# An expert stage in regions rounded up to 128 rows: 36 bodies of two blocks with an expert each

## The chip, the core and the metric

The kernel runs on one core of a Trainium2 chip. The metric is device time in microseconds (us), lower is better: the median of three runs was 1806.62 us (1804.37 to 1808.27). TensorE multiplies (PE in the profile, with PEld for its weight loads), VectorE (DVE), ScalarE (ACT) and GpSimd (POOL) do elementwise work, and SyncE (SP) issues DMAs. Each engine has its own instruction stream, whose sequencer also executes register instructions; the profile marks the sequencer's instructions with a q (PEldq is TensorE's sequencer).

## What is computed

Sixteen sequences of 256 tokens (256 features) pass through a cross attention, a transformer layer whose feed-forward part is a mixture of eight experts, a patch stage and a quantised product. The stage that changes is the mixture. Each token goes to its two best experts, and each expert is a two-layer network:

```
gate_logits = nx @ gate_W
topk_vals, topk_idx = jax.lax.top_k(gate_logits, TOP_K)          # TOP_K = 2 of N_EXPERTS = 8
for e in range(N_EXPERTS):
    h = jax.nn.gelu(jnp.einsum('bsd,fd->bsf', nx, fc1_w[e]) + fc1_b[e], approximate=False)   # 256 -> 1024
    y = jnp.einsum('bsf,df->bsd', h, fc2_w[e]) + fc2_b[e]                                    # 1024 -> 256
    moe_out = moe_out + y * dense_gates[..., e:e + 1]
```

There are 4096 tokens and so 8192 token-expert pairs. The kernel computes a pair only for the two chosen experts.

## The kernel before

The attention phase (0 to about 1066 us) scatters each token's normalised row twice into a DRAM buffer `xs`, into the region of each chosen expert. The expert phase reads regions back in tiles, and the last phase gathers the results from `ys`.

**Tiles.** A tile is 256 rows (`SLOTS`) of one expert. How many rows an expert got is known only at run time, so each region is rounded up to whole tiles, and the number of tiles is fixed at the worst case, (8192 + 8*255) // 256 = 39 (`NTILE`, L30). All 39 are always computed. A tile's expert (`ex7`) and its first row (`row_u`) stand in a table that VectorE computes on one partition from the counts (L1327 to L1348, 17 steps on the semaphore `s_tab`). Rows past the end of a region are zeroed beforehand: `pad` (L1230) writes 256 rows of zeros for each expert, four from SyncE's queue and four from ScalarE's.

**One body per tile.** `tiles_loop` (L1200) gives every engine the same sequence: 3 peeled bodies, a hardware loop of two bodies a turn, 2 peeled bodies at the end. In a body, j being the tile:
- SyncE (`load_x`, L1247) reads the tile's row from the table into a register (`value_load`) and loads 256 KB into `xt`, one tile ahead.
- TensorE (`body`, L1415) reads the tile's expert into a register, waits for that expert's weights (`s_split`) and for its input (`s_nl`), and then does FC1: for each of 8 slices f of the hidden features 6 matmuls into the PSUM bank `hb[f % 4]` (two halves of the features times three products of high and low bf16 parts, L1426), each with 256 columns, one per row of the tile. The weights' addresses contain the expert's register. From slice 4 on, a slice waits until ScalarE has read the bank (`s_gelu`). Then `turn_tile` transposes the next tile (L1410), and FC2 makes for each block k of 128 rows one bias product (L1436) and 24 matmuls (L1441) with the hidden part as the stationary operand.
- ScalarE reads the expert, applies Gelu to each slice with that expert's bias column (L1304), splits the next tile's input (L1292), copies the two results out of PSUM (L1310) and issues the store (L1312).
- VectorE splits each hidden slice into a high and a low bf16 part (L1369, L1372; `s_lo`), and weighs the next tile (L1359, L1362).

**Weights.** Expert 0 is loaded and split by ScalarE and VectorE ahead of the loop. GpSimd loads and splits the other seven (`split_weights`, L1263), in 4 parts of 512 KB each, while the first bodies run.

Of the kernel before, what the change touches and what calls it, by code (L numbers as in the profile page):

```python
# [29 lines left out]
NTILE = (TOPK * B * S + E * (SLOTS - 1)) // SLOTS  # L30
REGION = B * S + SLOTS
# [1115 lines left out]
def expert_phase(nc, io, keep, sem):  # L1147
# [9 lines left out]
    FILLED, TABLE = 1, 17  # L1157
    PEEL, LAST = 3, 2
    with ExitStack() as ctx:
# [10 lines left out]
        ex, ex7, row = sb("ex", [1, NTILE]), sb("ex7", [1, NTILE], U32), sb("row", [1, NTILE])  # L1170
        row_u, pad_u = sb("row_u", [1, NTILE], U32), sb("pad_u", [1, E], U32)
        zeros = sb("zeros", [P, D])
# [3 lines left out]
        is_ex = nf[0:1].rearrange("p k s -> p (k s)")[:, 0:NTILE * (E + 1)].rearrange("p (n e) -> p n e", e=E + 1)  # L1176
        ended = is_ex[:, :, 0:E]
# [4 lines left out]
        yt = [sb(f"yt{n}", [P, ST, D]) for n in range(2)]  # L1182
        pt = ctx.enter_context(nc.psum_tensor("pt", [P, KD, SLOTS], F32))
# [5 lines left out]
        s_eg, s_tab = sem("gate_exp"), sem("tile_table")  # L1189
# [40 lines left out]
        def pad(eng, experts):  # L1230

            eng.wait_ge(s_zero, 1)
            eng.wait_ge(s_tab, FILLED)
            for e in experts:
                r = eng.value_load(pad_u[0:1, e:e + 1], min_val=e * REGION, max_val=e * REGION + B * S)
                eng.dma_start(rows_of(xs, r, SLOTS), zeros[:].unsqueeze(1).broadcast_to((P, ST, D))).then_inc(s_padded, 16)

        @block.sync
        def _(sp):
            for n, (src, _) in enumerate(weight_parts(0)):  # L1240
                sp.dma_start(as_part(first[n], n), src).then_inc(s_first[n], 16)
            sp.dma_start(b1[:], io["fc1b"]).then_inc(s_b1, 16)
            pad(sp, range(0, E // 2))
            sp.wait_ge(s_padded, 16 * E)
            sp.wait_ge(s_tab, TABLE)

            def load_x(j, n, h):  # L1247
                r = sp.value_load(row_u[0:1, bass.ds(j, 1)], min_val=0, max_val=NROWS - SLOTS)
                wait(sp, s_t, j - 1)
                sp.dma_start(xt[n][:], rows_of(xs, r, SLOTS)).then_inc(s_xt[n], 16)  # L1250

            tiles_loop(sp, load_x)
            sp.wait_ge(s_plug, 4)
            sp.dma_start(keep["plug_d"][:, :], keep["plug"][0:B, :]).then_inc(s_plug_out, 16)
            sp.wait_ge(s_plug_out, 16)
            for n in range(2):
                sp.wait_ge(s_out[n], 16 * ((NTILE + 1 - n) // 2))

        @block.gpsimd
        def _(pool):  # L1260
            pool.memset(zeros[:], 0.0).then_inc(s_zero, 1)
# [21 lines left out]
        def _(act):  # L1283
# [15 lines left out]
            def body(j, n, h):  # L1299
                e = act.value_load(ex7[0:1, bass.ds(j, 1)], min_val=0, max_val=E - 1)  # L1300
                for f in range(FT):
                    act.wait_ge(s_h, j * FT + f + 1)
                    wait(act, s_lo, j * FT + f + 1 - NH)
                    act.activation(hf[:, f % NH, :], hb[f % NH][:, 0:SLOTS], ACT.Gelu, bias=b1[:, bass.ds(e * FT + f, 1)]).then_inc(s_gelu, 1)  # L1304
                if not isinstance(j, int) or j + 1 < NTILE:
                    x_high(j + 1)
                wait(act, s_out[n], h * 16)
                for k in range(ST):
                    act.wait_ge(s_y, j * ST + k + 1)
                    act.activation(yt[n][:, k, :], yb[k][:, 0:D], ACT.Copy).then_inc(s_yt, 1)  # L1310
                act.wait_ge(s_yt, j * ST + ST)
                act.dma_start(rows_of(ys, j * SLOTS, SLOTS), yt[n][:]).then_inc(s_out[n], 16)  # L1312
# [4 lines left out]
        def _(v):  # L1317
            count = [0]

            def after(ins):  # L1320
# [9 lines left out]
            after(v.tensor_scalar(tiles_i[:], fill[:], float(SLOTS - 1), None, ALU.add))  # L1330
            after(v.tensor_single_scalar(tiles_i[:], tiles_i[:], SLOTS.bit_length() - 1, op=ALU.arith_shift_right))
# [4 lines left out]
            after(v.scalar_tensor_tensor(out=starts[:, 1:E + 1], in0=ends[:], scalar=-float(SLOTS), in1=cf[:, CF_REG + 1:CF_REG + E + 1],  # L1336
                                         op0=ALU.mult, op1=ALU.add))
# [3 lines left out]
            after(v.tensor_reduce(ex[:], ended, AX.X, ALU.add))  # L1341
            after(v.tensor_tensor(is_ex[:], cf[0:1, CF_IOTA:CF_IOTA + E + 1].unsqueeze(1).broadcast_to((1, NTILE, E + 1)),
                                  ex[:].unsqueeze(2).broadcast_to((1, NTILE, E + 1)), ALU.is_equal))
            after(v.tensor_tensor(is_ex[:], is_ex[:], starts[0:1, :].unsqueeze(1).broadcast_to((1, NTILE, E + 1)), ALU.mult))
            after(v.tensor_reduce(row[:], is_ex[:], AX.X, ALU.add))
            after(v.scalar_tensor_tensor(out=row[:], in0=number, scalar=float(SLOTS), in1=row[:], op0=ALU.mult, op1=ALU.add))
            after(v.tensor_copy(row_u[:], row[:]))
            after(v.tensor_scalar(ex7[:], ex[:], float(E - 1), None, ALU.min))  # L1348
# [44 lines left out]
            after(v.tensor_scalar(shift[:], tiles[:], float(SLOTS), -float(REGION), ALU.mult, ALU.add))  # L1393
# [7 lines left out]
        def _(pe):  # L1401
            ones, idf = cb[:, CB_ONE:CB_ONE + P], cf[:, CF_ID:CF_ID + P]

            def turn_tile(j, n, h):

                pe.wait_ge(s_xt[n], h * 16 + 16)
                wait(pe, s_nf, j)
                for k in range(KD):
                    for s in range(ST):
                        last = pe.transpose(pt[:, k, s * P:(s + 1) * P], xt[n][:, s, k * P:(k + 1) * P], idf)  # L1410
                last.then_inc(s_t, 1)

            pe.wait_ge(s_tab, TABLE)

            def body(j, n, h):  # L1415
                e = pe.value_load(ex7[0:1, bass.ds(j, 1)], min_val=0, max_val=E - 1)
                one = bass.ds(e, 1)
                pe.wait_ge(s_split, (e + 1) * (2 * PARTS))
# [13 lines left out]
                for k in range(ST):  # L1432
# [382 lines left out]
```

## Time and profile before

| | before |
|---|---|
| median of three runs | 1806.62 us |
| the profiled execution | 1804.86 us, its span 1803.1 us |
| granted TensorE clock, mean over the span | 0.873 |
| expert phase, from TensorE's first FC1 matmul to its last FC2 matmul | 462.9 us (1094.91 to 1557.82) |
| TensorE busy in it | 444.7 us |
| GpSimd, VectorE, ScalarE busy in it | 112.9, 277.1, 188.7 us |

The phase is a quarter of the span. Times in the views are counted from the span's start. A matmul's duration includes its way through the array, so what a matmul costs in a dense stream is read from the distance between starts, not from its duration.

### The profile page before, as it was taken

Reading aid. Unit: us, or ns where it says so; the run is one execution under the profiler, and the core shown is the slowest. Engines: PE = TensorE matmul, PEld = TensorE weight load, DVE = VectorE, ACT = ScalarE, POOL = GpSimd, SP = SyncE. Lnnn points to the kernel's source line nnn. Section 1 sums busy time; section 2 is a strip of 40 time slices with the busy share of each in tenths; the row PEclk is TensorE's granted clock in tenths of the full one; section 3 lists DMA queues with packets and bytes.
Section 4 is the critical chain, followed back from the end, with each engine's and each line's share of the span. In section 5 each row is a group of like instructions: output and inputs, shape, how many; then the busy total and the mean of one; then the engine's idle time right before and its main releaser. Section 6 shows DMA issues by size and latency. Waiting matters only on the chain. (4 is left out here: it accounts for less than half of the span.)

```text
span 1803.1 us, 40346 instructions
## 1 busy us (share of the span) xinstructions
PE 1478.6 (82%) x12368; PEld 954.0 (53%) x12385; DVE 1128.1 (63%) x2870; ACT 714.0 (40%) x1429; POOL 547.4 (30%) x669
## 2 busy tenths in 40 slices
PE   2788988898888888888889827999999999676674
PEld 1244444444444444444444416788788888554553
DVE  4577666666766776766665435666665555467775
ACT  1355444454445444445445213344334444222222
POOL 4222223233223322332322114444420000255553
PEclk9899887987898888879979557999999999877777
DMA  2200100010001000100000024333321111223221
GB/s 79 75 24 7 36 31 27 15 35 29 23 17 35 29 8 33 35 29 6 29 19 13 12 72 134 106 99 104 99 76 47 47 47 41 61 78 93 85 80 49
DMA packets 64493, 88.42 MB, mean 49 GB/s; under 512 B 7587, under 2 KB 52019, under 8 KB 64438
## 3 DMA queue, kind: packets, MB, share of 16 engines
q1 hardware_dynamic: 42566, 44.95, 8.1%
q0 software_dynamic: 10176, 31.47, 5.9%
q10 hardware_dynamic: 11696, 11.27, 1.8%
q8 instruction: 33, 0.54, 0.1%
q14 instruction: 22, 0.18, 0.0%
HBM read 56.70 MB, written 30.97 MB: 49 GB/s over the span
## 5 line engine op out<-in xcount | busy, mean ns | idle before, releaser
L443 ACT ACTIVATE prob<-s 128x512 f32<-128x512 f32 (+1 forms) x512 | 273.7, 543 | 363.7 <-PE s L864 198.2
L569 DVE TENSOR_REDUCE negm_x<-s 128x2 f32<-128x512 f32 x256 | 171.7, 686 | 107.7 <-PE s L834 106.7
L1369 DVE CAST hid_h<-hf 128x256 bf16<-128x256 f32 x312 | 111.1, 357 | 159.0 <-ACT hf L1304 156.6
L569 DVE TENSOR_REDUCE negm_c<-s 128x2 f32<-128x256 f32 (+1 forms) x256 | 139.3, 550 | 91.1 <-PE s L836 88.9
L1426 PE MATMUL hb<-nx_h,w_h 128*128 128x256 bf16 x624 | 171.7, 275 | 12.1 <-ACT hf L1304 8.9
L1441 PE MATMUL yb<-w_h,hid_h 128*128 x624 | 170.0, 272 | 8.8 <-DVE hid_l L1372 8.1
L1304 ACT ACTIVATE hf<-hb,b 128x256 f32<-128x256 f32 x312 | 135.8, 475 | 100.5 <-PE hb L1426 79.2
L1426 PE MATMUL hb<-nx_l,w_h 128*128 128x256 bf16 x624 | 171.4, 275 | 0.0
L1426 PE MATMUL hb<-nx_h,w_l 128*128 128x256 bf16 x624 | 171.4, 275 | 0.0
L1441 PE MATMUL yb<-w_h,hid_l 128*128 x624 | 170.0, 272 | 0.0
L1441 PE MATMUL yb<-w_l,hid_h 128*128 x624 | 170.0, 272 | 0.0
L834 PE MATMUL s<-kt_x,qt_x 52*128 52x256 bf16 x512 | 119.0, 325 | 16.5 <-DVE negm_x L569 13.8
L1372 DVE TENSOR_TENSOR hid_l<-hf,hid_h 128x256 bf16<-128x256 f32 x312 | 129.3, 424 | 0.0
L905 PE MATMUL tb<-wqkv,nxt 128*128 128x512 f32 (+1 forms) x256 | 113.5, 570 | 0.4 <-ACT nxt L465 0.4
L860 PE MATMUL s<-qt_x,kt_x 64*128 64x256 bf16 x512 | 100.8, 282 | 8.9 <-DVE qt_x L561 6.0
L864 PE MATMUL s<-qt_c,kt_c 64*128 64x128 bf16 x768 | 100.9, 248 | 6.7 <-DVE qt_c L561 6.7
L378 POOL DMA_INDIRECT xs<-xh,placeu x64 | 64.5, 1008 | 135.2 <-DVE place L706 120.6
L879 PE MATMUL ob<-prob,v_x 128*32 128x256 f32 x1024 | 89.9, 438 | 0.4 <-ACT prob L443 0.3
L836 PE MATMUL s<-kt_c,qt_c 52*128 52x128 bf16 x768 | 89.6, 226 | 0.0
L843 PE MATMUL s<-cb 128*128 128x256 bf16 x256 | 82.2, 321 | 4.2 <-ACT prob L443 2.6
L879 PE MATMUL ob<-prob,v_c 128*32 128x256 f32 (+1 forms) x1024 | 84.6, 411 | 0.0
L825 PE MATMUL s<-cb 128*128 128x256 bf16 x256 | 73.9, 289 | 10.1 <-DVE negm_c L569 6.3
(291 smaller groups left out, 3074.1 us busy)
## 6 DMA issues: line engine op xcount, KB each, us to landing
wf<-in_fc POOLq DMA_DIRECT2D x28, 512.0 KB, 4.3
xt<-xs SPq DMA_DIRECT2D x39, 256.0 KB, 2.7
ys<-yt ACTq DMA_DIRECT2D x39, 256.0 KB, 2.1
ctxb<-in_ctx SPq DMA_DIRECT2D x16, 512.0 KB, 3.7
res<-in_x SPq DMA_DIRECT2D x16, 256.0 KB, 2.8
u_d<-uo SPq DMA_DIRECT2D x16, 256.0 KB, 2.4
u<-u_d SPq DMA_DIRECT2D x16, 256.0 KB, 2.7
out<-out_t SPq DMA_DIRECT2D x16, 256.0 KB
```

Of the source, the lines that this page charges most:

```text
L443: act.activation(prob[:, n % NPT, :, lo:S], s2[n % 2][:, :, lo:S], ACT.Exp).then_inc(p_full, 1)
L569: v.tensor_reduce(negm[k][:, qq, h0:h0 + 3:2], s1[n % 2][:, :, 0:keys], AX.X, ALU.max, negate=True).then_inc(s1_free, 1)
L834: last = pe.matmul(out[:, j, :], q, kt[k][r0:r0 + 52, h // 2, :], start=True, stop=True)
L860: last = pe.matmul(out[:, j, :], key, qt[k][r0:r0 + HB, h // 2, :], start=True, stop=True)
L864: last = pe.matmul(out[:, j, qs_], key, qt[k][r0:r0 + HB, h // 2, qs_], start=False, stop=j == 1 and qq == QT - 1)
L879: last = pe.matmul(ob[32 * col:32 * col + 32, quad, lo:S], v1[k][:, kk, 4 * quad + col, :], prob[:, (2 * m + col % 2) % NPT, col // 2, lo: ...
L905: pe.matmul(out, lhs[:, k, tt * P:(tt + 1) * P], w[:, k, lo:lo + n], start=k == 0, stop=False)
L1304: act.activation(hf[:, f % NH, :], hb[f % NH][:, 0:SLOTS], ACT.Gelu, bias=b1[:, bass.ds(e * FT + f, 1)]).then_inc(s_gelu, 1)
L1369: v.tensor_copy(hid[0][:, f, :], hf[:, f % NH, :]).then_inc(s_hi, 1)
L1372: v.tensor_tensor(hid[1][:, f - 1, :], hf[:, (f - 1) % NH, :], hid[0][:, f - 1, :], ALU.subtract).then_inc(s_lo, 1)
L1426: last = pe.matmul(hb[f % NH][:, 0:SLOTS], w1[wp][:, one, k, f * P:(f + 1) * P].rearrange("p o f -> p (o f)"), nx[xp][:, k, :], start=i == ...
L1441: last = pe.matmul(out, hid[hp][:, f, k * P:(k + 1) * P], w2[wp][:, one, f, :].rearrange("p o d -> p (o d)"), start=False, stop=f == FT - ...
```

## The change

Regions are rounded up to 128 rows and not to 256. A body still has 256 rows, but as two blocks of 128, each with an expert of its own. The number of blocks is (8192 + 8*127) // 128 = 71, rounded up to 72, so there are 36 bodies. Every engine that uses the expert reads two registers a body: TensorE and ScalarE two experts, SyncE two rows (and it issues two loads of 128 KB). FC1 is done for each block by itself, with 128 columns a matmul and 96 matmuls a body where there were 48; FC2 has the same matmuls as before, with the second block's weights addressed by the second register. Gelu is done in two halves of 128 columns, with a bias each. The table is computed with a block on each partition (small operations on 128 x 8), turned by two transposes on TensorE and copied once. The padding writes 128 rows an expert; its zeros now lie in `yt[1]`, for which ScalarE waits once in body 1. Four bodies are peeled at the start instead of three. The attention phase zeroes 4 spare tiles instead of 7.

```diff
-NTILE = (TOPK * B * S + E * (SLOTS - 1)) // SLOTS
-REGION = B * S + SLOTS
+NSUB = -(-((TOPK * B * S + E * (P - 1)) // P) // ST) * ST
+NTILE = NSUB // ST
+REGION = B * S + P
...
-    PEEL, LAST = 3, 2
+    PEEL, LAST = 4, 2
...
+        zeros = yt[1][:, 0, :]
...
-                eng.dma_start(rows_of(xs, r, SLOTS), zeros[:].unsqueeze(1).broadcast_to((P, ST, D))).then_inc(s_padded, 16)
+                eng.dma_start(xs[bass.ds(r, P), :], zeros).then_inc(s_padded, 16)
...
             def load_x(j, n, h):
-                r = sp.value_load(row_u[0:1, bass.ds(j, 1)], min_val=0, max_val=NROWS - SLOTS)
+                r = [sp.value_load(table[0:1, 0, bass.ds(j * ST + k, 1)], min_val=0, max_val=NROWS - P) for k in range(ST)]
                 wait(sp, s_t, j - 1)
-                sp.dma_start(xt[n][:], rows_of(xs, r, SLOTS)).then_inc(s_xt[n], 16)
+                for k in range(ST):
+                    sp.dma_start(xt[n][:, k, :], xs[bass.ds(r[k], P), :]).then_inc(s_xt[n], 16)
...
             def body(j, n, h):
-                e = act.value_load(ex7[0:1, bass.ds(j, 1)], min_val=0, max_val=E - 1)
+                e = [act.value_load(table[0:1, 1, bass.ds(j * ST + k, 1)], min_val=0, max_val=E - 1) for k in range(ST)]
                 for f in range(FT):
                     act.wait_ge(s_h, j * FT + f + 1)
                     wait(act, s_lo, j * FT + f + 1 - NH)
-                    act.activation(hf[:, f % NH, :], hb[f % NH][:, 0:SLOTS], ACT.Gelu, bias=b1[:, bass.ds(e * FT + f, 1)]).then_inc(s_gelu, 1)
+                    for k in range(ST):
+                        last = act.activation(hf[:, f % NH, k * P:(k + 1) * P], hb[f % NH][:, k * P:(k + 1) * P], ACT.Gelu,
+                                              bias=b1[:, bass.ds(e[k] * FT + f, 1)])
+                    last.then_inc(s_gelu, 1)
...
+                if isinstance(j, int) and j == 1:
+                    act.wait_ge(s_padded, 16 * E)
...
-            number = cf[0:1, CF_IOTA:CF_IOTA + NTILE]
-            after(v.tensor_tensor(ended, number.unsqueeze(2).broadcast_to((1, NTILE, E)),
-                                  ends[0:1, :].unsqueeze(1).broadcast_to((1, NTILE, E)), ALU.is_ge))
...
+            number = cf[:, CF_ROW:CF_ROW + 1]
+            after(v.tensor_scalar(ended[:], ends[:], number, None, ALU.is_le))
...
+            v.wait_ge(s_turned, 1)
+            after(v.tensor_copy(table[:].rearrange("p c n -> p (c n)"), hb[0][0:1, 0:2 * P]))
...
+            pe.wait_ge(s_tab, COLUMN)
+            for c in range(2):
+                last = pe.transpose(hb[0][0:1, c * P:(c + 1) * P], col[:, c:c + 1], idf)
+            last.then_inc(s_turned, 1)
             pe.wait_ge(s_tab, TABLE)
 
             def body(j, n, h):
-                e = pe.value_load(ex7[0:1, bass.ds(j, 1)], min_val=0, max_val=E - 1)
-                one = bass.ds(e, 1)
-                pe.wait_ge(s_split, (e + 1) * (2 * PARTS))
+                e = [pe.value_load(table[0:1, 1, bass.ds(j * ST + k, 1)], min_val=0, max_val=E - 1) for k in range(ST)]
+                one = [bass.ds(e[k], 1) for k in range(ST)]
+                pe.wait_ge(s_split, (e[ST - 1] + 1) * (2 * PARTS))
...
                 for f in range(FT):
                     wait(pe, s_gelu, j * FT + f + 1 - NH)
-                    i = 0
-                    for k in range(KD):
-                        for wp, xp in ((0, 0), (0, 1), (1, 0)):
-                            last = pe.matmul(hb[f % NH][:, 0:SLOTS], w1[wp][:, one, k, f * P:(f + 1) * P].rearrange("p o f -> p (o f)"),
-                                             nx[xp][:, k, :], start=i == 0, stop=i == 3 * KD - 1)
-                            i += 1
+                    for s in range(ST):
+                        i = 0
+                        for k in range(KD):
+                            for wp, xp in ((0, 0), (0, 1), (1, 0)):
+                                last = pe.matmul(hb[f % NH][:, s * P:(s + 1) * P], w1[wp][:, one[s], k, f * P:(f + 1) * P].rearrange("p o f -> p (o f)"),
+                                                 nx[xp][:, k, s * P:(s + 1) * P], start=i == 0, stop=i == 3 * KD - 1)
+                                i += 1
                     last.then_inc(s_h, 1)
...
-                    pe.matmul(out, ones, rows[:, bass.ds(e * D + RW_FC2, D)], start=True, stop=False)
+                    pe.matmul(out, ones, rows[:, bass.ds(e[k] * D + RW_FC2, D)], start=True, stop=False)
...
-                                             w2[wp][:, one, f, :].rearrange("p o d -> p (o d)"), start=False, stop=f == FT - 1 and hp == 1)
+                                             w2[wp][:, one[k], f, :].rearrange("p o d -> p (o d)"), start=False, stop=f == FT - 1 and hp == 1)
```

## Rows read from the trace of the kernel before

**Rows 1.** Busy time by stretch of the expert phase: busy (x instructions), clock, DMA.
```profile
1094.91:1557.82 462.91, 444.70 (x3974) 385.30 (x3974) 277.14 (x752) 188.69 (x428) 112.85 (x80) 0.99 0.24 73
```

**Rows 2.** TensorE's waits, 1100 to 1558: total us, times, longest us.
```profile
PE hb L1426 <- ACT hf L1304: 8.9, 15, 0.9
PE yb L1441 <- DVE hid_l L1372: 8.1, 7, 1.4
```

**Rows 3.** Timeline of TensorE about 1420: start us, us, instruction.
```profile
1420.83 0.27 PE L1426 MATMUL hb<-nx_h,w_h 128*128 128x256 bf16 x1
1420.94 0.27 PE L1426 MATMUL hb<-nx_l,w_h 128*128 128x256 bf16 x1
```

**Rows 4.** Timeline of ScalarE over two body boundaries (brackets: idle before).
```profile
1421.03 0.38 ACT L1310 ACTIVATE yt<-yb 128x256 f32<-128x256 f32 x1 [2.35 <-PE yb L1441]
...
1423.56 2.70 ACT L1304 ACTIVATE hf<-hb,b 128x256 f32<-128x256 f32 x6 [2.14 <-PE hb L1426]
...
1432.89 0.38 ACT L1310 ACTIVATE yt<-yb 128x256 f32<-128x256 f32 x1 [2.34 <-PE yb L1441]
...
1434.75 2.70 ACT L1304 ACTIVATE hf<-hb,b 128x256 f32<-128x256 f32 x6 [1.47 <-PE hb L1426]
...
1446.61 2.71 ACT L1304 ACTIVATE hf<-hb,b 128x256 f32<-128x256 f32 x6 [2.14 <-PE hb L1426]
```

**Rows 5.** TensorE's sequencer by line: ns min/median/max, first and last start; at the load.
```profile
L1205 PEldq COMPARE_BRANCH  x1: 215/215/215, 1419.0 to 1419.0; - x1
...
L1416 PEldq FUSED_REGOPS  x2: 42/96/151, 1430.8 to 1431.2; - x2
...
L1418 PEldq FUSED_REGOPS  x1: 42/42/42, 1431.5 to 1431.5; - x1
```

**Rows 6.** The same view over FC1: slices 0 to 3, then 4 to 7.
```profile
L1426 PEldq FUSED_REGOPS  x8: 46/46/51, 1432.0 to 1433.8; - x8
L1426 PEldq ALU_OP  x8: 32/32/32, 1432.1 to 1434.0; - x8
...
L1426 PE MATMUL hb<-nx_h,w_h x6: 272/272/273, 1432.7 to 1434.3; 128*128 128x256 bf16 x6
...
L1426 PEldq FUSED_REGOPS  x8: 46/46/46, 1435.3 to 1437.3; - x8
L1426 PEldq ALU_OP  x8: 32/32/32, 1435.4 to 1437.4; - x8
```

**Rows 7.** The same view over FC2's first block.
```profile
L1441 PEldq ALU_OP  x16: 32/32/32, 1438.0 to 1440.1; - x16
...
L1435 PEldq EVENT_SEMAPHORE  x1: 51/51/51, 1440.4 to 1440.4; - x1
```

**Rows 8.** Matmuls of 128 columns with new weights each (attention), TensorE's timeline.
```profile
632.87 1.07 PE L791 MATMUL tb<-cb,ks_c 128*128 128x128 bf16 x16 [0.89 <-DVE v_c L623]
```

**Rows 9.** Matmuls of 8 columns with new weights each, the same view.
```profile
973.39 0.17 PE L946 MATMUL tb<-hot,cb 128*128 128x8 bf16 x1
973.42 0.17 PE L947 MATMUL tb<-hot,cb 128*128 128x8 bf16 x1
```

**Rows 10.** ScalarE's largest group by shape: xcount, busy us, mean ns, idle before.
```profile
L1304 ACT ACTIVATE hf<-hb,b 128x256 f32<-128x256 f32 x312 | 135.8, 475 | 100.5 <-PE hb L1426 79.2 <-DVE hid_l L1372 14.7
```

**Rows 11.** SyncE's DMA issues at the start of the phase, its timeline.
```profile
1075.84 5.17 SPq L1236 DMA_DIRECT2D xs<-zeros  x4
1087.53 5.29 SPq L1250 DMA_DIRECT2D xt<-xs  x3
```

**Rows 12.** GpSimd's second split of each weight part: durations, first and last start.
```profile
L1276 POOL TENSOR_TENSOR w_l<-wf,w_h x28: 2119/2132/2480, 1090.9 to 1332.3; 128x1024 f32 x24, 128x1024 bf16<-128x1024 f32 x4
```

**Rows 13.** Busy time by stretch, columns as in rows 1: two stretches of the attention.
```profile
230.20:240.40 10.20, 7.73 (x89) 5.37 (x83) 6.85 (x19) 4.45 (x8) 2.23 (x4) 1.00 0.01 2
240.40:250.70 10.30, 9.62 (x74) 3.70 (x75) 8.20 (x27) 4.77 (x13) 4.32 (x5) 0.50 0.25 79
```

**Rows 14.** FC1's line in the phase's first 6 us, at the lower clock (as rows 5).
```profile
L1426 PE MATMUL hb<-nx_l,w_h x9: 421/421/421, 1095.1 to 1100.2; 128*128 128x256 bf16 x9
```

More of the change, by code:

```diff
@@ L1156, in expert_phase @@
     PARTS = (KD * F + FT * D) // CHUNK
-    FILLED, TABLE = 1, 17
-    PEEL, LAST = 3, 2
+    FILLED, COLUMN, TABLE = 1, 16, 17
+    PEEL, LAST = 4, 2
     with ExitStack() as ctx:
@@ L1169, in expert_phase @@
         one8, shift = sb("one8", [P, E]), sb("shift", [P, E])
-        ex, ex7, row = sb("ex", [1, NTILE]), sb("ex7", [1, NTILE], U32), sb("row", [1, NTILE])
-        row_u, pad_u = sb("row_u", [1, NTILE], U32), sb("pad_u", [1, E], U32)
-        zeros = sb("zeros", [P, D])
+        ended, is_ex, ex, col = sb("ended", [P, E]), sb("is_ex", [P, E + 1]), sb("ex", [P, 1]), sb("col", [P, 2])
+        table, pad_u = sb("table", [1, 2, P], U32), sb("pad_u", [1, E], U32)
         s_plug, s_plug_out = sem("plug_steps"), sem("plug_stored")
@@ L1175, in expert_phase @@
         nf = sb("nf", [P, KD, SLOTS])
-        is_ex = nf[0:1].rearrange("p k s -> p (k s)")[:, 0:NTILE * (E + 1)].rearrange("p (n e) -> p n e", e=E + 1)
-        ended = is_ex[:, :, 0:E]
         move, moved = (nf[:, n, 0:B * TOPK * QT] for n in range(2))
@@ L1188, in expert_phase @@
         s_first, s_high0 = [sem(f"w_first{n}") for n in range(PARTS)], sem("w_first_high")
-        s_eg, s_tab = sem("gate_exp"), sem("tile_table")
+        s_eg, s_tab, s_turned = sem("gate_exp"), sem("tile_table"), sem("table_turned")
         s_xt, s_t, s_nf, s_nh, s_nl = [sem(f"x_tile{n}") for n in range(2)], sem("x_turned"), sem("x_weighed"), sem("x_high"), sem("x_low")
@@ L1260, in _ @@
         def _(pool):
-            pool.memset(zeros[:], 0.0).then_inc(s_zero, 1)
+            pool.memset(zeros, 0.0).then_inc(s_zero, 1)
             def split_weights(e):
@@ L1329, in _ @@
             after(v.tensor_tensor(fill[:], base[:], cf[:, CF_REG:CF_REG + E], ALU.subtract))
-            after(v.tensor_scalar(tiles_i[:], fill[:], float(SLOTS - 1), None, ALU.add))
-            after(v.tensor_single_scalar(tiles_i[:], tiles_i[:], SLOTS.bit_length() - 1, op=ALU.arith_shift_right))
+            after(v.tensor_scalar(tiles_i[:], fill[:], float(P - 1), None, ALU.add))
+            after(v.tensor_single_scalar(tiles_i[:], tiles_i[:], P.bit_length() - 1, op=ALU.arith_shift_right))
             after(v.tensor_copy(tiles[:], tiles_i[:]))
@@ L1335, in _ @@
             after(v.tensor_copy(starts[:, 0:1], cf[:, CF_REG:CF_REG + 1]))
-            after(v.scalar_tensor_tensor(out=starts[:, 1:E + 1], in0=ends[:], scalar=-float(SLOTS), in1=cf[:, CF_REG + 1:CF_REG + E + 1],
+            after(v.scalar_tensor_tensor(out=starts[:, 1:E + 1], in0=ends[:], scalar=-float(P), in1=cf[:, CF_REG + 1:CF_REG + E + 1],
                                          op0=ALU.mult, op1=ALU.add))
-            number = cf[0:1, CF_IOTA:CF_IOTA + NTILE]
-            after(v.tensor_tensor(ended, number.unsqueeze(2).broadcast_to((1, NTILE, E)),
-                                  ends[0:1, :].unsqueeze(1).broadcast_to((1, NTILE, E)), ALU.is_ge))
[L1341 to L1348, printed above, removed]
+            number = cf[:, CF_ROW:CF_ROW + 1]
+            after(v.tensor_scalar(ended[:], ends[:], number, None, ALU.is_le))
+            after(v.tensor_reduce(ex[:], ended[:], AX.X, ALU.add))
+            after(v.tensor_scalar(is_ex[:], cf[:, CF_IOTA:CF_IOTA + E + 1], ex[:, 0:1], None, ALU.is_equal))
+            after(v.tensor_tensor(is_ex[:], is_ex[:], starts[:], ALU.mult))
+            after(v.tensor_reduce(col[:, 0:1], is_ex[:], AX.X, ALU.add))
+            after(v.scalar_tensor_tensor(out=col[:, 0:1], in0=number, scalar=float(P), in1=col[:, 0:1], op0=ALU.mult, op1=ALU.add))
+            after(v.tensor_scalar(col[:, 1:2], ex[:], float(E - 1), None, ALU.min))
+            assert count[0] == COLUMN
+            v.wait_ge(s_turned, 1)
+            after(v.tensor_copy(table[:].rearrange("p c n -> p (c n)"), hb[0][0:1, 0:2 * P]))
             assert count[0] == TABLE
@@ L1392, in _ @@
             place = keep["place"][:].rearrange("p b n -> p (b n)")
-            after(v.tensor_scalar(shift[:], tiles[:], float(SLOTS), -float(REGION), ALU.mult, ALU.add))
+            after(v.tensor_scalar(shift[:], tiles[:], float(P), -float(REGION), ALU.mult, ALU.add))
             after(v.tensor_copy(moved, place))
@@ L1404, in turn_tile @@
             def turn_tile(j, n, h):
-                pe.wait_ge(s_xt[n], h * 16 + 16)
+                pe.wait_ge(s_xt[n], (h + 1) * (16 * ST))
                 wait(pe, s_nf, j)
```

## The prediction, made before the change was run

> **What bounds the kernel now.** I looked first at the stretch of the expert phase [rows 1]: TensorE is busy for 444.7 of 462.9 us, at a granted clock of 0.99, and the other engines for 61% or less. TensorE's waits in it [rows 2] are small: 8.9 us for Gelu and 8.1 us for VectorE's split. The timeline [rows 3] shows matmuls of 256 columns 0.109 us apart. A body has 48 of them in FC1, 50 in FC2 and 4 transposes, 102 x 0.109 = 11.1 us, and two bodies take 23.05 us (1423.56 to 1446.61) [rows 4]. So 39 bodies at 11.5 us are 449 us, and the waits of the first 20 bodies make up the rest of 462.9. Counted by columns, three bodies fewer would save 3 x 11.5 = 35 us.
>
> The next look decides: TensorE's sequencer. Busy shares leave register instructions out, but a line's own view lists them. In FC1 each group of three matmuls has two, one fused register operation and one addition, which make the addresses of the high and the low weights (8 and 8 for four slices of two groups each) [rows 6]; each slice has one more for the value it waits for. In the first four slices 17 steps from one register instruction to the next take 2.0 us (1432.0 to 1434.0), in the last four 18 take 2.1 us. In FC2's first block 19 (16 on this line, 4 more for waits) take 2.1 us [rows 7]. That is 0.11 to 0.12 us each, whether a matmul lies between or not; I take 0.115. An FC1 slice costs the sequencer 5 x 0.115 = 0.57 us and the array 6 x 0.109 = 0.65 us: today the sequencer is a little the faster. It starts FC1 at 1432.0 where the first matmul runs at 1432.7 [rows 6], so it is hidden.
>
> **The change part by part.** *Fewer bodies*: 36 instead of 39.
>
> *FC1 on the array*: 96 matmuls of 128 columns. Sixteen such, with new weights each, took 1.07 us [rows 8]. One alone lasts about 0.22 us (an estimate midway between 0.17 for 8 columns [rows 9] and 0.27 for 256 [rows 3]), so (1.07 - 0.22) / 15 = 0.057 us apart: 96 x 0.057 = 5.5 us, against 5.2 before. FC2 and the transposes stay at 54 x 0.109 = 5.9 us.
>
> *FC1 on the sequencer*: the group of three matmuls remains the unit in which an address is made, but there are four groups a slice instead of two. So a slice has 4 x 2 + 1 = 9 register instructions, 9 x 0.115 = 1.04 us, and FC1 8 x 1.04 = 8.3 us. The array needs 5.5. TensorE waits for its own sequencer.
>
> *The rest of the body on the sequencer*, for which no head start is left: the read of the expert and the set-up, 1430.8 to 1432.0 = 1.2 us, and a second read, 1430.8 to 1431.5 = 0.7 us [rows 5, 6]. From FC1's last address to FC2's first, less one instruction, 0.5 us; FC2's first block 1438.0 to 1440.4 = 2.4 us [rows 6, 7]. FC2's second block made no addresses before, since it took those of the first; with another expert it makes 17, 17 x 0.115 + 0.15 for a semaphore = 2.1 us. Sum: 1.2 + 0.7 + 8.3 + 0.5 + 2.4 + 2.1 = 15.2 us. Every second body also passes the loop's branch (0.215 [rows 5] and two register instructions, 0.4), so a loop body takes 15.4 us on average. A peeled one waits for constants and needs some 13 register instructions fewer: 13.7. Within FC2 the array (5.5 us) is slower than the sequencer (4.5), so it ends about 1 us behind and idles about 1 us at the next read. Nothing else of the old waits is left: Gelu is asked for at slice 4, now 4 us after FC1's start.
>
> *All bodies*: 30 x 15.4 + 6 x 13.7 = 544 us, counted from the first FC1 matmul to the last FC2 matmul (the first reads drop out, the last matmuls' lag comes in, both about 1.5 us). Before it was 462.9: **+81 us**.
>
> *Gelu in halves*: 16 operations a body instead of 8. One of 256 columns takes 0.475 us [rows 10]; a half takes between 0.24 and 0.475, I take 0.37 (nearer to the whole, as short operations are mostly fixed cost). ScalarE is then busy for some 7.5 of 15.4 us: hidden, 0. Its second read of 0.7 us falls between the last copy and Gelu, where FC1's first four slices cover it; without that cover it is the price in the first rival.
>
> *SyncE*: one read and one DMA issue more a body, queued ahead of nothing but the next load, one body ahead of use: 0. *ScalarE's wait for the padding* in body 1 stands ahead of that body's copies and store, and comes some 20 us after the padding has landed: 0. *Wait for the later expert's weights*: GpSimd makes 28 parts in 241 us [rows 12], 35 us an expert; the bodies use an expert in 4.4 x 15 = 66 us: 0. *Three writes of zeros fewer in the attention, the table in small steps with two transposes*: both lie beside longer work (the table ends 9 us ahead of the first load): 0.
>
> *Start*: the first load is issued at 1087.53, after the eight 256 KB writes of zeros, the last issued at 1081.0 [rows 11]. Half the bytes should land up to 3 us earlier; a second read and a second issue on SyncE give back 1.1. I take -1.5 (bounds -3 and +1). *First body*: it runs at the lower clock for its first 5 us, where 128 columns cost 5.1 / 48 = 0.106 us (24 matmuls of 256 columns in 5.1 us) [rows 14], more than the sequencer's 0.087: +1. *VectorE's splits beside GpSimd's work* in the first bodies can still end late at FC2's last slice: they cost 8.1 us in the old pace [rows 2], with 4 us more a body I take +2.
>
> Sum on the profiled execution: 81 - 1.5 + 1 + 2 = +82.5. Its time is 1804.86 us (span 1803.1), so 1887.4; the median of the runs lies 1.8 us above the profiled one. I predict **1888 us**.
>
> *Bounds of the unknown costs.* No row shows the new instruction stream. If a second block's group needed one register instruction and not two, each body loses 16 x 0.115 = 1.84 us and the time is 1888 - 36 x 1.84 = 1822. If addresses kept for FC2 had to be made again, 8 more instructions a block add 1.84: 1954. I hold to the count of before, since each group still addresses two weight tensors, and give each end half its way: 1855 to 1921.
>
> **The rivals.** *First, the sequencer keeps up, and the change is faster.* This would be so if register instructions ran beside each other once the array is not full. For it: today they never hold the array up. Against it: their distance is the same wherever the queue is free [rows 6, 7]. Then the array sets the body, with a new wait at FC1's fifth slice: ScalarE goes from its copy to Gelu in 2.53 or 1.86 us [rows 4], plus 0.7 for the second read and 0.62 for two halves, 3.85 or 3.2 us; the slice is due 4 x 0.68 - 0.2 = 2.5 us after the copy's start. With 0.1 for the signal that is 1.1 us a body: 5.5 + 5.9 + 1.1 = 12.5, and 36 x 12.5 = 450. Of the 13 us that the early bodies wait today I let half go into the new wait: 456.5, that is -6.4, and with the start -1.5: 1804.9 - 7.9 + 1.8 = **1799 us**. The point from which this rival decides is a body of (462.9 + 1.5) / 36 = 12.9 us, a group of three matmuls in 0.16 instead of 0.23 us.
>
> *Second, the weight load no longer hides under half a matmul.* Matmuls of 8 columns start 0.03 us apart [rows 9]; if that came on top, 96 x (0.057 + 0.03) = 8.4 us. If it alone acted, a body is 8.4 + 5.9 + 0.1 = 14.4 and the phase 36 x 14.4 + 3 = 521: **1863 us**. Against it: in rows 8 every matmul has new weights. The Trainium skill, "TensorE: Matmul & The Clock Gate", section "Back-to-back issue gap", says that a stream of weight loads and matmuls with 128 columns sustains about 81 ns a matmul. By that, as an estimate, FC1 would take 7.8 us and the time be some 20 us below this rival's. The row, at 57 ns, disagrees. With the sequencer at 87 ns a matmul neither figure would be seen.
>
> *Third, the clock falls as well.* After 10 us with TensorE busy for 7.73 of 10.2 us the clock fell to 0.50, from 2.4 to 1.2 GHz [rows 13]; with 0.057 of work in 0.087 us of FC1 and a pause of 1 us a body it might fall here. At that level matmuls of 128 columns need 0.106 us, so FC1 is dense again and the clock should return before FC2. If it stayed low through FC2 in every second body, that costs 18 x 5.5 = 99 us: **1987 us**. Against it: the phase held 1.00 through waits of up to 1.4 us [rows 1, 2].
>
> **How the numbers follow.** Forecast 73%, first rival 13% (of it 10 faster, 2 the same, 1 slower), second 6%, third 8%. The range takes in the bounds above and the second rival, and reaches part of the way to the third: 1840 to 1930. About 0.2% (4 us) is what a measurement of this kernel can tell from no change. Faster by more 10%, within it 2%, slower 88%.
>
> **What would show it.** Right: TensorE's sequencer has 32 fused operations and 32 additions a body in FC1's line and 72 reads in all; FC1's slices are 1.0 us apart with idle before a matmul that no semaphore explains; no wait of FC1 for Gelu is left; ScalarE's and VectorE's idle times grow; the body is 15.4 us. The first rival shows as slices 0.68 us apart and a wait for Gelu at the fifth. The second shows as matmuls evenly 0.085 apart in each group of three, with the sequencer ahead. The third shows as a clock well below 0.99. The prediction fails if the addresses take fewer register instructions than counted.

## The result, and the profile after

The changed kernel takes 1913.38 us (median of four runs, 1905.71 to 1920.0) against 1805.49 us for the kernel before in the same comparison (1799.35 to 1808.27): a ratio of 1.0585, 95% interval 1.0551 to 1.0619. That is slower, as forecast, and inside the range, but 25 us above the 1888 us that I named. The profiled execution is the slowest of the four, 1920.0 us with a span of 1918.3.

The stage by stretches, columns as in [rows 1]: the first four bodies, the loop bodies with GpSimd's splits beside them, the loop bodies after those, and the whole stage.

```profile
1098.42:1162.58 64.16, 57.87 (x601) 45.53 (x601) 37.86 (x76) 26.16 (x77) 28.33 (x23) 0.97 0.32 98
1162.58:1349.54 186.96, 162.76 (x1650) 122.03 (x1651) 101.57 (x209) 69.36 (x209) 77.61 (x59) 1.00 0.28 84
1365.36:1629.97 264.61, 245.36 (x2551) 192.31 (x2551) 112.52 (x323) 107.20 (x323) 0.00 (x0) 0.99 0.11 34
1098.42:1673.23 574.81, 522.46 (x5395) 404.53 (x5396) 279.91 (x696) 226.81 (x683) 105.95 (x81) 0.99 0.18 56
```

The stage went from 462.9 us [rows 1] to 574.8: +111.9 us, where the forecast had +81 and 3 more for the clock and the splits. The third line is 17 bodies: 264.61 / 17 = 15.57 us each (forecast 15.4). The second is 11 bodies: 17.0 us each on average (its last, with GpSimd already done, took 15.3). The first is the four peeled ones: 16.0 us (forecast 13.7). So the quiet body is nearly as forecast, and most of the miss lies where GpSimd works. The clock is as it was.

FC1 of one quiet body in the list of its line, TensorE's sequencer and its weight loads (durations in ns, then first and last start):

```profile
L1436 PEldq FUSED_REGOPS  x32: 46/46/56, 1552.2 to 1560.2; - x32
...
L1436 PEldq ALU_OP  x32: 32/32/32, 1552.4 to 1560.4; - x32
L1436 PEld LDWEIGHTS hb<-nx_h,w_l x32: 95/96/96, 1552.4 to 1560.4; 128*128 x32
```

And the start of the same FC1 on TensorE's timeline:

```profile
1552.34 0.23 PE L1436 MATMUL hb<-nx_h,w_h 128*128 128x128 bf16 x1 [1.40 <-issue]
1552.40 0.22 PE L1436 MATMUL hb<-nx_l,w_h 128*128 128x128 bf16 x1
1552.46 0.22 PE L1436 MATMUL hb<-nx_h,w_l 128*128 128x128 bf16 x1
1552.58 0.23 PE L1436 MATMUL hb<-nx_h,w_h 128*128 128x128 bf16 x1
...
1553.39 0.23 PE L1436 MATMUL hb<-nx_h,w_h 128*128 128x128 bf16 x1
```

32 fused operations and 32 additions stand where [rows 6] had 16 and 16. A group starts every 0.237 us: two matmuls follow at 0.06 us and then 0.12 us pass until the next. From slice to slice it is 1.05 us (1552.34 to 1553.39), forecast 1.04. Ahead of the body TensorE waits 1.40 us for "issue", that is, for no semaphore. Its waits over the whole stage say the same (columns as in [rows 2]); the wait of FC1 for Gelu in [rows 2] is gone:

```profile
PE hb L1436 <- issue: 38.6, 34, 1.6
PE yb L1451 <- DVE hid_l L1377: 11.8, 12, 1.7
```

Gelu in halves costs what I took, 365 ns (from the page's groups), and TensorE never waits for it:

```profile
L1305 ACT ACTIVATE hf<-hb,b 128x128 f32<-128x128 f32 x576 | 177.8, 365 | 172.8 <-PE hb L1436 169.3
```

Now the early bodies. VectorE's second split of each slice, first in the stretch with GpSimd, then without (min/median/max in ns):

```profile
L1377 DVE TENSOR_TENSOR hid_l<-hf,hid_h x120: 405/417/2344, 1103.2 to 1343.9; 128x256 bf16<-128x256 f32 x120
...
L1377 DVE TENSOR_TENSOR hid_l<-hf,hid_h x168: 415/418/421, 1352.9 to 1669.1; 128x256 bf16<-128x256 f32 x168
```

And the end of the body that began at 1179.89, on three timelines (VectorE, GpSimd, TensorE):

```profile
1189.84 2.68 DVE L1377 TENSOR_TENSOR hid_l<-hf,hid_h 128x256 bf16<-128x256 f32 x2
...
1190.02 2.22 POOL L1276 TENSOR_TENSOR w_l<-wf,w_h 128x1024 f32 x1 [0.24 <-POOL w_h L1273]
...
1191.30 0.27 PE L1451 MATMUL yb<-w_h,hid_l 128*128 x1
1192.65 0.27 PE L1451 MATMUL yb<-w_h,hid_h 128*128 x1 [1.08 <-DVE hid_l L1377]
```

GpSimd's split of a weight part starts at 1190.02 and ends at 1192.24. VectorE's last split of the body stays until just after that, 2.34 us instead of 0.42. TensorE needs it for FC2's last slice, and its sequencer stands at that wait with the second block's addresses and the next body's reads queued behind it: it makes no address from 1191.0 to 1192.6. In each of the ten loop bodies beside GpSimd it stands for 1.2 to 1.7 us at the wait for the last slice's split or for the one before. In every other body it is VectorE's copy of the last slice to `hid_h`, with the split before it queued behind, that GpSimd's split holds, as in the next one:

```profile
1206.90 2.21 DVE L1374 CAST hid_h<-hf 128x256 bf16<-128x256 f32 x1
```

### The profile page after: what moved, and what is told of

The parts are those of the page before. It is cut to its first block and busy times, and to the rows that moved or that the text cites. A ratio compares the mean times of both kernels' runs of the same rounds, so it can differ in the third digit from the quotient of the medians.

```text
span 1918.3 us, 45565 instructions
## 1 busy us (share of the span) xinstructions
PE 1560.8 (81%) x13792; PEld 974.0 (51%) x13809; DVE 1128.8 (59%) x2813; ACT 752.6 (39%) x1684; POOL 539.7 (28%) x669
## 5 line engine op out<-in xcount | busy, mean ns | idle before, releaser
L1436 PE MATMUL hb<-nx_h,w_h 128*128 128x128 bf16 x1152 | 262.8, 229 | 42.7 <-issue 38.6
L1436 PE MATMUL hb<-nx_l,w_h 128*128 128x128 bf16 x1152 | 253.5, 221 | 0.0
L1436 PE MATMUL hb<-nx_h,w_l 128*128 128x128 bf16 x1152 | 253.1, 221 | 0.0
L1305 ACT ACTIVATE hf<-hb,b 128x128 f32<-128x128 f32 x576 | 177.8, 365 | 172.8 <-PE hb L1436 169.3
L1436 PEld LDWEIGHTS hb<-nx_h,w_h 128*128 x1152 | 111.3, 97 | 128.2 <-issue 59.9
L1451 PE MATMUL yb<-w_h,hid_h 128*128 x576 | 156.9, 272 | 12.0 <-DVE hid_l L1377 11.8
L1451 PE MATMUL yb<-w_h,hid_l 128*128 x576 | 156.9, 272 | 0.0
L1451 PE MATMUL yb<-w_l,hid_h 128*128 x576 | 156.9, 272 | 0.0
L1436 PEld LDWEIGHTS hb<-nx_l,w_h 128*128 x1152 | 114.7, 100 | 0.0
L1436 PEld LDWEIGHTS hb<-nx_h,w_l 128*128 x1152 | 111.5, 97 | 1.3
```

The costliest lines, as they stand in the source:

```text
L1305: last = act.activation(hf[:, f % NH, k * P:(k + 1) * P], hb[f % NH][:, k * P:(k + 1) * P], ACT.Gelu, bias=b1[:, bass.ds(e[k] * FT + f, 1)])
L1436: last = pe.matmul(hb[f % NH][:, s * P:(s + 1) * P], w1[wp][:, one[s], k, f * P:(f + 1) * P].rearrange("p o f -> p (o f)"), nx[xp][:, k, s ...
L1451: last = pe.matmul(out, hid[hp][:, f, k * P:(k + 1) * P], w2[wp][:, one[k], f, :].rearrange("p o d -> p (o d)"), start=False, stop=f == FT ...
```

## The experiments

A time without a ratio is one execution. The kernel before took 1799 to 1813 us in its own executions, so small effects are read in the stage or in a body and not in the whole time.

**Which part of the pace is the sequencer's: FC1 without address work.**

```diff
-  w1[wp][:, one[s], k, f * P:(f + 1) * P].rearrange("p o f -> p (o f)")
+  w1[wp][:, 0, k, f * P:(f + 1) * P]
```

> The changed kernel, with FC1 of both blocks always taking the weights of expert 0 (so FC1's result is left out for the other experts); FC2, the reads of the two experts and all else stay. FC1's line then has no register instruction for addresses, only the 8 for its waits. If TensorE's sequencer sets the pace: FC1's slices fall from 1.05 us to what the array or Gelu allow, the sequencer needs some 1.9 + 0.9 + 0.5 + 2.4 + 2.1 + 0.4 = 8.2 us a body and is hidden, and the body is the array's 5.5 + 5.9 plus a wait for Gelu of up to 1.1: 11.5 to 12.5 us, the stage 420 to 465 us and the time 1760 to 1815 us. If instead the weight loads under matmuls of 128 columns set FC1's pace: the slices stay at 1.05 us, the quiet body at 15.3 to 15.8 us and the time near 1910 us.

1809.15 us. FC1's line has no register instruction left, and its matmuls stand 0.057 us apart, evenly (the first lines of FC1 in a quiet body):

```profile
1452.65 0.23 PE L1436 MATMUL hb<-nx_h,w_h 128*128 128x128 bf16 x1 [0.50 <-issue]
1452.72 0.22 PE L1436 MATMUL hb<-nx_l,w_h 128*128 128x128 bf16 x1
1452.77 0.22 PE L1436 MATMUL hb<-nx_h,w_l 128*128 128x128 bf16 x1
1452.83 0.22 PE L1436 MATMUL hb<-nx_h,w_h 128*128 128x128 bf16 x1
...
1453.16 0.22 PE L1436 MATMUL hb<-nx_h,w_h 128*128 128x128 bf16 x1
```

The quiet body is 12.38 us (14 in 173.32). So 3.2 of its 15.57 us go with FC1's addresses, and the weight loads are not the cause. The 1 us above the array's 11.4 is for the most part not a wait for Gelu, which I had expected: from 1352 to 1552 us, some 16 bodies, TensorE's matmuls wait 12.1 us for "issue", at the reads of the two experts, and its weight loads wait 2.5 us for ScalarE, at most 0.3 us at a time.

**The same matmuls without more address work, in the kernel before.**

```diff
+  for s in range(ST):
...
-  last = pe.matmul(hb[f % NH][:, 0:SLOTS], w1[wp][:, one, k, f * P:(f + 1) * P].rearrange("p o f -> p (o f)"),
-                   nx[xp][:, k, :], start=i == 0, stop=i == 3 * KD - 1)
+      last = pe.matmul(hb[f % NH][:, s * P:(s + 1) * P], w1[wp][:, one, k, f * P:(f + 1) * P].rearrange("p o f -> p (o f)"),
+                       nx[xp][:, k, s * P:(s + 1) * P], start=i == 0, stop=i == 3 * KD - 1)
```

> The kernel before, with FC1 done as two blocks of 128 columns, both with the tile's one expert: 96 matmuls of 128 columns as in the changed kernel, but the second block finds its addresses already made, so a slice keeps its 5 register instructions. If the sequencer sets the changed kernel's pace: FC1 costs 96 x 0.057 = 5.5 us instead of 5.2, the body 0.3 us more, 39 x 0.3 = 12 us, the time some 1817 us (1800 to 1830). If weight loads set it: FC1 costs 8.4 us, 39 x 3.2 = 125 us more, 1930 us.

1807.61 us. The loop's turns (two bodies each) in the sequencer's list, quiet stretch, this kernel:

```profile
L1205 PEldq FUSED_REGOPS  x8: 68/68/68, 1350.6 to 1513.9; - x8
```

Seven turns of two bodies lie between the eight marks: 163.3 / 14 = 11.66 us a body, where the kernel before has 11.53 (eight marks from 1350.1 to 1511.5). Twice as many matmuls of half the size cost 0.13 us a body. The second rival falls with this. The Trainium skill ("TensorE: Matmul & The Clock Gate", section "Back-to-back issue gap") gives about 81 ns a matmul for such a stream; by that, as an estimate, FC1 would have grown by 2.6 us, which this run does not bear out.

**What the early bodies wait for.** TensorE waits ahead of its first transposes until all weights are split:

```diff
+  pe.wait_ge(s_split, E * (2 * PARTS))
   turn_tile(0, 0, 0)
```

> The changed kernel, with TensorE waiting ahead of its first transposes until GpSimd has split all experts' weights (some 235 us later than now); the bodies then run without GpSimd beside them. If the 16.5 to 17.8 us of the early bodies come from VectorE's splits being held by GpSimd's: all loop bodies take 15.3 to 15.9 us, the peeled ones about 15 or less, the stage from the first FC1 matmul to the last of FC2 555 us (550 to 560) instead of 574.8, and the whole time some 2130 us. If the early bodies are long for a reason of their own (instruction fetch, the loop's entry, the clock): the stage stays near 575 us.

2130.98 us, with this stage (columns as above) and these splits on VectorE:

```profile
1330.80:1884.54 553.74, 517.46 (x5396) 407.76 (x5396) 239.80 (x696) 226.82 (x683) 0.00 (x0) 0.99 0.10 33
```

```profile
L1377 DVE TENSOR_TENSOR hid_l<-hf,hid_h x288: 417/419/422, 1335.1 to 1880.4; 128x256 bf16<-128x256 f32 x144
```

All loop bodies now take 15.3 to 16.2 us, the first four 14.2 to 15.0. In these two executions GpSimd beside the bodies costs 574.8 - 553.7 = 21.1 us.

**Held by one operation, or slowed by a share?** GpSimd's operations in four pieces:

```diff
-  pool.tensor_tensor(low, got, high, ALU.subtract).then_inc(s_split, 1)
+  for q in pieces:
+      last = pool.tensor_tensor(low[q], got[q], high[q], ALU.subtract)
+  last.then_inc(s_split, 1)
```

(and the copy to `high` in the same way)

> The changed kernel, with each of GpSimd's two operations on a weight part done as four of a quarter of the size. If VectorE waits for the end of the one GpSimd operation that runs: its longest split falls from 2.34 us to under 1.0 us, the early loop bodies from 17.0 to about 15.8 us, the stage to 557 to 562 us and the time to some 1900 us (against 1913 to 1920). If the two engines only share a rate, so that the work and not its pieces count: the early bodies stay at 17.0 us and the time at 1913 to 1920 us.

1896.77 us. VectorE's longest split is now 0.89 us, beside pieces of 0.67 us; behind it, the stage:

```profile
L1382 DVE TENSOR_TENSOR hid_l<-hf,hid_h x134: 404/420/894, 1097.3 to 1349.8; 128x256 bf16<-128x256 f32 x134
```

```profile
1093.08:1649.26 556.18, 518.63 (x5395) 406.47 (x5396) 266.52 (x695) 225.64 (x683) 140.37 (x244) 0.99 0.19 58
```

The same work in smaller pieces gives back 18.6 of the 21.1 us: VectorE is held until the one operation ends. GpSimd was even busier, 140.4 us instead of 106.0. The Trainium skill says it so ("SBUF — State Buffer", section "SBUF: two separate sides"): the two engines share a pair of ports that one instruction holds for its whole length while the other is blocked; among the VectorE operations that this concerns are those with two SBUF inputs, as this split has. These rows agree.

**FC2's second set of addresses.**

```diff
-  w2[wp][:, one[k], f, :]
+  w2[wp][:, one[0], f, :]
```

> The changed kernel, with FC2 of the second block taking the first block's expert (its result is left out where the two differ), so that it makes no addresses of its own: 17 register instructions fewer a body, the same matmuls. If the sequencer's sum sets the body: 17 x 0.115 = 2.0 us less, the quiet body 13.6 us (mean now 15.57), the time 1835 to 1860 us. If FC2, which the array does in 5.5 us and the sequencer in 4.5, hides its own addresses: at most the 1 us that the array idles at the next read is saved, the quiet body 14.6 us and the time 1875 us or more.

1876.05 us; the quiet body is 14.68 us (seven marks of the loop from 1395.1 to 1571.2), 0.9 less than with the addresses, not the 2.0 that my sum had for them. The sequencer's list shows why (FC2's addresses, the next read), and the end of FC2 on TensorE's timeline:

```profile
L1451 PEldq ALU_OP  x16: 32/32/32, 1494.1 to 1496.2; - x16
...
L1425 PEldq TENSOR_LOAD <-table x2: 299/300/302, 1497.8 to 1498.6; - x2
```

```profile
1499.52 0.27 PE L1451 MATMUL yb<-w_h,hid_l 128*128 x1
1499.79 0.23 PE L1436 MATMUL hb<-nx_h,w_h 128*128 128x128 bf16 x1
```

The sequencer passes the second block's 25 matmuls without addresses between 1496.4 and 1497.7, 1.3 us, where the same stretch of a quiet body of the changed kernel takes 2.2 us (1563.4 to 1565.6): 0.9 saved. It stands 16 matmuls ahead of the array when the first read begins, which covers 1.8 of the 2.1 us until FC1's first matmul: the array ends FC2 at its own pace and idles little. So my price of 0.115 us for a register instruction contains the matmuls issued between two of them, though I had taken it as the same with a matmul between or without. These stay when the addresses go.

**Does the same work cost anything where the array is slower?** The kernel before with a second read, used by FC2's second block:

```diff
   e = pe.value_load(ex7[0:1, bass.ds(j, 1)], min_val=0, max_val=E - 1)
+  again = pe.value_load(ex7[0:1, bass.ds(j, 1)], min_val=0, max_val=E - 1)
...
+  own = [e, again]
-  w2[wp][:, one, f, :]
+  w2[wp][:, bass.ds(own[k], 1), f, :]
```

> The kernel before, with the tile's expert read twice by TensorE's sequencer and FC2's second block addressed by the second register: 0.7 + 2.0 = 2.7 us of register work more a body, the matmuls unchanged. If register instructions cost only what the sequencer's sum exceeds the array's: the sum goes from 9.1 to 11.8 us against the array's 11.5, so the quiet body goes from 11.52 to 11.8 to 12.0 us, +10 to +20 us, 1812 to 1825 us. If they cost their price wherever they stand: +2.7 us a body, 39 x 2.7 = 105 us, 1908 us.

1828.24 us, against 1808.81 for the kernel before on the same chip: 19 us, where 105 would have been the full price. The quiet body is 11.89 us (nine marks from 1343.6 to 1533.9), +0.36, some 14 us in 39 bodies. Register work counts only beyond what the array covers.

**Do the early bodies follow GpSimd's parts?** In the changed kernel two bodies take as long as four parts, which one would not expect of collisions by chance. A memset behind each part was to move the parts apart:

```diff
   pool.tensor_tensor(low, got, high, ALU.subtract).then_inc(s_split, 1)
+  pool.memset(idle[:], 0.0)
```

> The changed kernel, with a memset of 128x128 behind each of GpSimd's weight parts, so that a part takes some 0.25 us longer (8.56 us on average now). If the early bodies are locked to GpSimd's parts (a body lasts until the second part's split has let go of VectorE, so two parts a body): the early loop bodies grow from 17.0 us to twice the new distance, 17.5 to 17.7 us, and there are one or two more of them (13); the stage 581 to 586 us, the time 1920 to 1926 us. If the bodies are long only by the work that lies beside them: their length stays at 17.0 us or falls, as GpSimd is idle for a larger share.

1906.17 us, and inconclusive: the memset of 0.20 us lay in the time in which GpSimd waits for its own split anyway, and the parts in the later stretch stayed 8.54 us apart, a pair of bodies 34.15 us. Only from the eighth body on were the bodies long; the first seven took 15.6 to 16.3 us. Then the memset was put where nothing hides it:

```diff
+  pool.memset(idle[:], 0.0)
   pool.tensor_copy(high, got).then_inc(s_split, 1)
```

> The changed kernel, with the memset of 128x128 (0.20 us in the run before this one, where it lay in the 0.7 us in which GpSimd waits for its own split and so made no part longer) now between the landing of a part and its first split, where GpSimd waits for nothing else. Parts should be 8.70 to 8.75 us apart instead of 8.54. If the early bodies are locked to the parts, two parts a body: a pair of bodies in the locked stretch takes as long as four parts, 34.8 to 35.0 us instead of 34.2. If their length is the work beside them and not the distance of the parts: a pair stays at 34.2 us or less.

1911.62 us. The loop's turns (two bodies) and GpSimd's splits over the same stretch, first in the changed kernel:

```profile
L1204 PEldq COMPARE_BRANCH  x4: 207/208/208, 1229.3 to 1331.7; - x4
...
L1276 POOL TENSOR_TENSOR w_l<-wf,w_h x13: 2119/2217/2225, 1224.3 to 1326.6; 128x1024 f32 x13
```

and here:

```profile
L1204 PEldq COMPARE_BRANCH  x4: 207/208/208, 1219.9 to 1323.8; - x4
...
L1277 POOL TENSOR_TENSOR w_l<-wf,w_h x13: 2124/2132/2217, 1223.6 to 1327.5; 128x1024 f32 x13
```

Three turns took 102.4 us and twelve parts 102.3; now 103.9 and 103.9. A turn went from 34.13 to 34.63 us with four parts, though less than the 34.8 expected, as the parts grew by 0.13 us only. Where no body ran beside them, in the run that waits for all splits, the parts stood as close:

```profile
L1276 POOL TENSOR_TENSOR w_l<-wf,w_h x28: 2113/2116/2120, 1095.4 to 1324.8; 128x1024 f32 x24, 128x1024 bf16<-128x1024 f32 x4
```

That is 8.50 us a part (229.4 / 27) against 8.53 in the changed kernel, so the bodies take the parts' pace and not the other way round: the early bodies are locked. The likely way, read from the timelines, is that a body that would end sooner runs into the second part's split, is held until its end, and so meets the next but one at the same place.

**A branch for bodies whose blocks have one expert.**

```diff
+  with pe.If(e[0] == e[1]):
+      for f in range(FT):
...
+          last = pe.matmul(hb[f % NH][:, 0:SLOTS], w1[wp][:, one[0], k, f * P:(f + 1) * P].rearrange("p o f -> p (o f)"),
+                           nx[xp][:, k, :], start=i == 0, stop=i == 3 * KD - 1)
...
+  with pe.Else():
```

The first branch does FC2 with the addresses of `one[0]` too, the second is the changed kernel's code. ScalarE has the same branch, with its reads ahead of its copies, and GpSimd works in pieces.

> The changed kernel, with a branch on TensorE and on ScalarE: a body whose two blocks have the same expert does FC1 with 256 columns, Gelu in one piece and FC2 with the addresses of the first block, as the kernel before; the others (at most 7, as there are 8 experts) do as in the changed kernel. ScalarE reads the experts ahead of its copies instead of behind them, and GpSimd's splits are in four pieces. If the second set of addresses was the cost: 29 bodies of 11.5 and 7 of 15.4 us, 441 us, 22 us under the kernel before: 1783 us (1770 to 1795). If the two reads and the branch lie open in each body: 1 us more in 29 bodies, 1812 us.

1819.79 us, against 1808.81 for the kernel before on that chip, and above both expectations. Only two of the 36 bodies were mixed here. The quiet body is 11.93 us, of which some is "issue" again (over the whole stage):

```profile
PE hb L1452 <- issue: 28.5, 27, 4.1
```

Most of the loss is in the first six bodies, 15.5 to 18.1 us each. In the first two the sequencer reads the next expert only 2.3 and 2.4 us after FC2's last matmul, behind the jump over the other branch; why was not tried. So the branch takes away most of what the second set of addresses costs, but as made it is no gain over the kernel before.

**The version that beats both.** The kernel before, with GpSimd's operations in four pieces and ScalarE's read of the expert ahead of its copies instead of behind them:

```diff
   def body(j, n, h):
       e = [act.value_load(ex7[0:1, bass.ds(j, 1)], min_val=0, max_val=E - 1)]
+      store(j - 1, 1 - n, h - 1 + n)
       for f in range(FT):
...
-      wait(act, s_out[n], h * 16)
-      for k in range(ST):
...
```

(`store` holds the two copies and the store of one tile)

> The kernel before, with GpSimd's splits in four pieces and ScalarE's read of the expert ahead of its copies. If the early bodies of the kernel before are long by VectorE's splits behind GpSimd's: 39 bodies of 11.5 us, 449 us, 13 us less, 1791 us; with the read moved the quiet body may fall from 11.52 towards the array's 11.1 us, down to 1778 us. If only the read counts, or neither: 1790 to 1806 us.

1781.4 us. The timed runs, of both edits and of the pieces alone:

> The kernel before with both edits, GpSimd's splits in four pieces and ScalarE's read of the expert ahead of its copies, timed: 1781 us in one look against 1809 on the same chip, a ratio of 0.985; expected 0.983 to 0.988.

> The kernel before with GpSimd's splits in four pieces alone, timed. If the collisions of the splits make the early bodies long and ScalarE's read behind the copies makes the quiet body 11.52 instead of 11.13 us: the quiet body stays at 11.5 us, the early ones come near it, 39 x 11.52 = 449 us, 13 us less than before, a ratio of 0.993 (0.990 to 0.995). If the pieces do nothing in the kernel before: 1.000.

Both edits: 1782.81 us, ratio to the kernel before 0.9879 (0.9854 to 0.9904). The pieces alone: 1791.82 us, ratio 0.9924 (0.9899 to 0.995). The stage with both (columns as above), and with the pieces alone:

```profile
1093.49:1534.41 440.92, 438.46 (x3973) 389.51 (x3974) 278.08 (x752) 198.28 (x428) 144.02 (x242) 1.00 0.25 76
```

```profile
1099.49:1548.93 449.44, 439.65 (x3974) 387.54 (x3974) 254.26 (x752) 189.31 (x428) 172.53 (x243) 1.00 0.24 75
```

With both, TensorE is busy for 438.5 of 440.9 us, and 30 of the 38 distances from body to body are 11.13 or 11.14 us: the array's 102 x 0.109. The pieces alone leave the body at 11.5 us and save 462.9 - 449.4 = 13.5 us. The moved read was not run alone; its 8.5 us are the difference of these two stages.

## Why the prediction was right, and where it missed

**What bounds the stage.** Right: TensorE's sequencer does, through addresses. Take them from FC1, and the body falls by 3.2 us; add the matmuls without them, and it grows by 0.13. The array's price of 128 columns, 0.057 us, was right too.

**FC1.** 9 x 0.115 = 1.04 us a slice was forecast, 1.05 measured.

**The body's sum.** 15.4 forecast, 15.57 measured in the changed kernel. Its terms are what each stretch takes on the sequencer, matmuls included; they are not what removing the addresses gives. The second block stood in it with 2.1 us, and without its addresses the body is only 0.9 shorter. The sum held because in the changed kernel the sequencer is never far enough ahead for the array to set the end.

**Peeled and loop bodies without GpSimd.** The step that took 13 register instructions off the peeled bodies at 0.115 us each was too bold: without GpSimd beside them the first four take 14.4, 14.4, 14.2 and 15.0 us where I had 13.7. A peeled body has even 17 fewer than a loop body without the branch (101 against 118 of fused operations and additions), but is only 0.9 us shorter (14.44 against 15.3), 0.05 us each, with the same matmuls. That is some 4 us for the six; the loop bodies' 0.2 us each is some 6 us more. So the stage without GpSimd is 553.7 us against 544 + 1 for the clock: 8.7 us of the miss.

**VectorE's splits beside GpSimd's.** This is the step that failed most: I took +2 us, since [rows 2] show 8.1 us of waits and a body would have 4 us more. It is 21.1 us, 19.1 more than forecast. More time in FC1 doesn't help the last slice, whose split is wanted 26 matmuls, some 2.8 us, after FC1 ends however long that was. A split of 2.1 us on GpSimd [rows 12] holds it for up to that long; and the sequencer, with no head start left, passes each such wait on. Locked to the parts, nearly each early body pays.

**The start.** The rows of SyncE, as in [rows 11]:

```profile
1076.92 0.36 SPq L1240 DMA_DIRECT2D wf<-in_fc  x1
...
1080.44 4.50 SPq L1235 DMA_DIRECT2D xs<-yt  x4
1090.03 3.08 SPq L1250 DMA_DIRECT2D xt<-xs  x4
```

The phase began at 1076.92 instead of 1072.30, and the first matmul came 21.5 us later instead of 22.6: -1.1, where I took -1.5. The later begin is no effect of the change that the runs show: in the runs of both kernels and their variants (the one that waits for all splits aside) the stage began between 1089.8 and 1099.5. It adds 5.0 us to this execution's distance from the forecast.

Together: 8.7 + 19.1 + 5.0 - 0.2 at the end = 32.6 us between 1887.4, forecast for a profiled execution, and 1920.0. That the time still lies inside the range is in part luck: the room above 1888 us was made for addresses made a second time and for a falling clock, neither of which came, and the longer bodies filled it.

**The rivals.** The first said that the sequencer keeps up: it doesn't. Its body of 12.5 us is about what FC1 without addresses made (12.38), though for the most part by open reads and not by a wait for Gelu. The second fell with the halves in the kernel before. The third fell with the clock of 0.99. The bounds of the unknown stream were not needed: each group made two addresses, and FC2's first block kept its count of 16.

## What to carry to other kernels

Count the instructions of an engine's sequencer beside its array time, and see which of the two is ahead at each boundary: address arithmetic is free until its sum passes the array's, and then smaller operations with more addresses pay in full. A term of such a sum is not what removing its addresses would bring: the matmuls issued between them stay, and the other side takes over as soon as it has a lead. Where VectorE and GpSimd both work out of SBUF, cut GpSimd's operations short, since a long one can hold the one result that everybody waits for, body after body.

## What the runs showed of the hardware

The sequencer's lead over the array seems to stop at 16 or 17 matmuls. When it starts the next body's first read, 16 of FC2's matmuls have not yet started in the kernel before, with the halves, with FC2's addresses shared and in the version that beats both (11 to 13 where the loop's branch comes first, 17 in some peeled bodies), however much time it had. In quiet bodies of the changed kernel it is 8, or 3 to 4. That would be 1.75 us of cover at 0.109 us a matmul. No run varied it by itself, so it stays a reading.

The bodies and GpSimd's parts, which in that stretch wait for each other at no semaphore, fell into step: 2 bodies to 4 parts, 34.13 to 34.1 us and 34.63 to 34.6. Whether and when that sets in differs from kernel to kernel: the changed kernel had long bodies from the fourth on, the run with the hidden memset from the eighth, at 570.2 us of stage. In the run with the second read it looks like 2 bodies to 3 parts (26.4 to 26.2 us). And it goes the other way too: with the pieces alone in the kernel before, the bodies kept their pace and the parts, 9.5 to 10.1 us apart at first, came 11.19 and 11.86 us apart by turns, as the bodies do. There GpSimd pays for the step and the bodies don't.
